# A three-layer interaction network: Strassen's scheme on twelve chunks a block instead of eight

### Which function is being tuned?

```python
# r_inputs [2048, 39, 16]; W0 [39*39, 128]; W1, W2 [64*39, 128]; all float32
x0 = prev = inputs
for i, f in enumerate([128, 128, 128]):
    h = prev.shape[1]
    Wr = Ws[i].reshape(h, M, f)
    z = relu(einsum('bhk,bmk,hmf->bfk', prev, x0, Wr) + bs[i][None, :, None])
    results.append(z[:, :64])
    prev = z[:, 64:]
pooled = sum(concatenate(results, axis=1), axis=-1)
return pooled @ W_lin
```

### What was edited?

A third pair of tiles, (5, 6), joins Strassen's scheme, so that twelve of layer 1's chunks a block are in it; the chunks that follow the last pair and are done by halves become three instead of four. The half chunk T1 is laid out over 128 partitions and 512 columns, from two new buffers (`x_t1`, `prev_t1`; ScalarE fills the latter), and in layer 2 it comes as the sixth run instead of the first. The channel sums are folded by DMA down to 64 columns (4 steps for layers 0 and 1, 3 for layer 2) and VectorE only weighs them. The leftovers' `x_rep_s` shares the buffer of the third `more`; their product moves into layer 2 of the even blocks, and their load waits for `more_used`.

```diff
-    PAIR_TILES = [(1, 2), (3, 4)]
-    FOUR = 2 * len(PAIR_TILES)
-    FOUR_AT = 2, 10
+    PAIR_TILES = [(1, 2), (3, 4), (5, 6)]
+    SIX = 2 * len(PAIR_TILES)
+    SIX_AT = 2, 10
...
-    RUNS_PAIRED = [(0, 1), (1, 1), *((p, 2) for p in range(2, 14, 2)), (14, 1), (15, 1), (16, 2), (18, 2)]
+    RUNS_PAIRED = [(0, 1), (1, 1), *((p, 2) for p in range(2, 16, 2)), (16, 1), (17, 1), (18, 2)]
-    BY_HALF = 16
+    BY_HALF = 17
+    RUNS2 = [*RUNS[1:T1_AT + 1], RUNS[0], *RUNS[T1_AT + 1:]]
...
+        x_rep_s = more[:, len(PAIR_TILES) - 1, :, :].rearrange("p n c -> p (n c)")
...
                     if u == 0:
                         sp.wait_ge(split_used, j + 2)
+                        sp.wait_ge(more_used, i * 2 - 1)
                         load_left([i + 2, i + 3])
...
-                if layer == 2 and t == T1:
-                    k = slice(HALF * u, HALF * u + HALF)
-                    mul = nc.vector.tensor_tensor(left2[k, :], old[k, :], new[k, :], ALU.mult)
+                if t == T1:
+                    to = left2[:, u, :] if layer == 2 else prod[:, s, 0:BANK]
+                    mul = nc.vector.tensor_tensor(to, prev_t1[:], x_t1[:, u, :], ALU.mult)
...
                     products1_paired(i, u, j + u, j, i * (2 * CH))
                     mix(i, u)
-                    if u == U - 1:
-                        product_left(j * U + (1 + U))
-                    channel_sum2(i - 2, folded=i * 32 - 32)
                     products0(i + 1)
-                    channel_sum01(i - 1, 1 - u, folded=i * 32 - 32)
-                    products2(i, u, i * (2 * CH) + CH)
+                    weigh_folded01(i - 1, 1 - u, i * (16 * FOLDS01) - 16 * FOLDS01)
+                    weigh_folded2(i - 2, i * (16 * FOLDS2) - 16 * FOLDS2)
+                    if u == 0:
+                        products2(i, u, i * (2 * CH) + CH, range(TAIL_RUNS))
+                        product_left(i + (1 + U))
+                        products2(i, u, i * (2 * CH) + CH, range(TAIL_RUNS, NR))
+                    else:
+                        products2(i, u, i * (2 * CH) + CH)
...
-                quarter(acc0[low, u, 0, q2], s6[1], diff[:, 1, :], stop=(a == 1))
-                quarter(acc0[up, u, 0, q2], s6[0], diff[:, 0, :], stop=(a == 1)).then_inc(more_used, 1)
+                quarter(acc0[low, u, 0, q2], s6[1], diff[:, 1, :])
+                quarter(acc0[up, u, 0, q2], s6[0], diff[:, 0, :])
+                half = QTR // 2
+                quarter(acc0[low, u, 0, BANK - QTR:BANK - half], s6[2], diff[:, 2, 0:half], stop=(a == 1))
+                quarter(acc0[up, u, 0, BANK - half:BANK], s6[2], diff[:, 2, half:QTR], stop=(a == 1)).then_inc(more_used, 1)
...
+            def spread_t1(h, acc, layer, u):
+                k = slice(HALF * (h ^ u), HALF * (h ^ u) + HALF)
+                return nc.scalar.activation(prev_t1[k, :], acc[HALF:P, h, :], ACT.Relu,
+                                            bias=bias[HALF:P, layer:layer + 1])
```

More of the change, by code:

```diff
@@ L45, in cin_kernel @@
     RUN_OF = [n for n, (_, w) in enumerate(RUNS) for _ in range(w)]
+    T1_AT = 5
+    RUNS2 = [*RUNS[1:T1_AT + 1], RUNS[0], *RUNS[T1_AT + 1:]]
+    RUN_OF2 = [next(n for n, (p, w) in enumerate(RUNS2) if p <= pos < p + w) for pos in range(CH)]
     NR = len(RUNS)
@@ L92, in cin_kernel @@
     assert RUN_OF[TAIL] == TAIL_RUNS and all((CH + TAIL + p) % RING + w <= RING for p, w in RUNS_LAST)
-    assert sorted(ORDER_PAIRED) == list(range(CH)) and all(p % RING + FOUR <= RING for p in FOUR_AT)
+    assert sorted(ORDER_PAIRED) == list(range(CH)) and all(p % RING + SIX <= RING for p in SIX_AT)
     with ExitStack() as ctx:
@@ L119, in cin_kernel @@
         x_seed = sb("x_seed", [P, NB])
-        x_rep_s = sb("x_rep_s", [P, BANK])
         x_rot_s = sb("x_rot_s", [P, BANK])
-        x_bc = sb("x_bc", [P, U, T + 2, NB])
+        x_bc = sb("x_bc", [P, U, T + 1, NB])
+        x_t1 = sb("x_t1", [P, U, BANK])
         prev = [[sb(f"prev{l}{a}", [P, NB]) for a in range(2)] for l in (1, 2)]
+        prev_t1 = sb("prev_t1", [P, BANK])
         prod = sb("prod", [P, RING, NB])
-        diff = sb("diff", [P, 2, QTR])
-        more = sb("more", [P, 2, 2, QTR])
-        mixed = diff
+        diff = sb("diff", [P, len(PAIR_TILES), QTR])
+        more = sb("more", [P, len(PAIR_TILES), 2, QTR])
+        x_rep_s = more[:, len(PAIR_TILES) - 1, :, :].rearrange("p n c -> p (n c)")
+        sum01, sum2 = more[:, 0, 0, 0:BB], more[:, 0, 0, BB:2 * BB]
+        mixed = diff[:, 0:2, :]
         w0m_sb = prod[:, RING - 1, 0:(C0 + 1) * F].rearrange("p (c f) -> p c f", f=F)
@@ L285, in load_bc_t1 @@
             def load_bc_t1(i, u, loaded):
-                src = rows_of(i, M - 1, [[0, P], [1, NB]])
-                sp.dma_start(x_bc[:, u, T1, :], src).then_inc(loaded, 16)
+                for h in range(NH):
+                    k = HALF * (h ^ u)
+                    src = rows_of(i, M - 1, [[0, HALF], [1, BANK]], BANK * h)
+                    sp.dma_start(x_t1[k:k + HALF, u, :], src).then_inc(loaded, 16)
             def load_bc_groups(i, u, groups):
@@ L401, in product @@
                 s = (phase + pos) % RING
-                old, new = prev[layer - 1][a], x_bc[:, u, t, :]
-                if layer == 2 and t == T1:
-                    k = slice(HALF * u, HALF * u + HALF)
-                    mul = nc.vector.tensor_tensor(left2[k, :], old[k, :], new[k, :], ALU.mult)
+                old = prev[layer - 1][a]
+                if t == T1:
+                    to = left2[:, u, :] if layer == 2 else prod[:, s, 0:BANK]
+                    mul = nc.vector.tensor_tensor(to, prev_t1[:], x_t1[:, u, :], ALU.mult)
                 elif w == 2:
@@ L408, in product @@
                     mul = nc.vector.tensor_tensor(prod[:, s:s + w, :], twice, x_bc[:, u, t:t + w, :], ALU.mult)
[L409 to L412, removed]
                 else:
-                    mul = nc.vector.tensor_tensor(prod[:, s, :], old[:], new, ALU.mult)
+                    mul = nc.vector.tensor_tensor(prod[:, s, :], old[:], x_bc[:, u, t, :], ALU.mult)
                 mul.then_inc(prod_ready, 1)
@@ L468, in more_products @@
             def more_products(i, a):
-                s = FOUR_AT[a] % RING
+                s = SIX_AT[a] % RING
                 n1, n2 = slice(BANK, BANK + QTR), slice(BANK + QTR, NB)
                 dve.wait_ge(more_used, i * 2 + (a - 3))
-                dve.wait_ge(prod_ready, i * (2 * NR) + RUN_OF_PAIRED[FOUR_AT[a] + FOUR - 1] + 1)
-                nc.vector.tensor_tensor(diff[:], prod[:, s:s + FOUR:2, n1], prod[:, s:s + FOUR:2, n2],
+                dve.wait_ge(prod_ready, i * (2 * NR) + RUN_OF_PAIRED[SIX_AT[a] + SIX - 1] + 1)
+                nc.vector.tensor_tensor(diff[:], prod[:, s:s + SIX:2, n1], prod[:, s:s + SIX:2, n2],
                                         ALU.subtract).then_inc(diff_ready, 1)
                 dve.wait_ge(diff_ready, i * 2 + (a - 3))
-                second = prod[:, s + 1:s + FOUR:2, BANK:NB].rearrange("p k (n c) -> p k n c", c=QTR)
-                twice = diff[:].rearrange("p k (o c) -> p k o c", o=1).to_broadcast([P, 2, 2, QTR])
+                second = prod[:, s + 1:s + SIX:2, BANK:NB].rearrange("p k (n c) -> p k n c", c=QTR)
+                twice = diff[:].rearrange("p k (o c) -> p k o c", o=1).to_broadcast([P, len(PAIR_TILES), 2, QTR])
                 nc.vector.tensor_tensor(more[:], second, twice, ALU.add).then_inc(more_ready, 1)
@@ L516, in mix @@
                 dve.wait_ge(chunk_used, i * (2 * CH) + (RING + BY_HALF))
-                nc.vector.tensor_tensor(acc1[:, 1, :], acc1[:, 1, :], mixed[:].rearrange("p n c -> p (n c)"),
+                nc.vector.tensor_tensor(acc1[:, 1, :], acc1[:, 1, :], mixed.rearrange("p n c -> p (n c)"),
                                         ALU.add).then_inc(mix_added, 1)
             def products2(i, u, first, part=range(NR), last=False, phase=CH):
-                runs = RUNS_END if last else RUNS
+                runs = RUNS_END if last else RUNS2
                 for n in part:
@@ L526, in products2 @@
                         dve.wait_ge(left_half_ready, 1)
[L527 to L530, removed]
+                    elif pos in (0, 1, 11):
+                        dve.wait_ge(prev_ready[1], i * 2 + (1 if pos == 1 else 2))
                     if pos > 0:
@@ L535, in channel_sum, with channel_sum01 @@
             def channel_sum(total, res):
-                return nc.vector.tensor_reduce(total[:], res.rearrange("p (k b) -> p b k", b=BB),
+                return nc.vector.tensor_reduce(total, res[:].rearrange("p (k b) -> p b k", b=BB),
                                                mybir.AxisListType.X, ALU.add)
[L540 to L545, removed]
+            def channel_sum01(i, a, n):
+                dve.wait_ge(res01_ready, i * 2 + 3)
@@ L546, in channel_sum01 @@
                 dve.wait_ge(pooled01, i + 1)
[L547 to L549 removed]
+                channel_sum(sum01, res01[a]).then_inc(sum01_ready, 1)
```

(97 more changed lines are left out.)

78 lines of the change are left out of this document (36 added, 42 removed).

### What did one profiled run look like?

How to read it: one execution, slowest core, us unless ns; L and a number is a source line. 1 busy time by engine, 2 the same in 40 slices (tenths; PEclk the granted TensorE clock), 3 DMA queues, 4 the chain that set the end, 5 groups by cost and what they waited for, 6 DMA issues and landing times.

```text
span 1968.6 us, 29931 instructions
## 1 busy us (share of the span) xinstructions
PE 1962.8 (100%) x10304; PEld 739.1 (38%) x10304; DVE 1912.1 (97%) x1445; ACT 586.7 (30%) x717; POOL 154.5 (8%) x186
## 2 busy tenths in 40 slices
PE   9999999999999999999999999999999999999999
PEld 3333343333333333333343333333333333333333
DVE  8989999999999999999999999999999999999988
ACT  2333223332133322333222332223332133322332
POOL 1001000010100100001000010010100100000000
DMA  7999988788977889778798777987778977789720
GB/s 179 189 194 186 188 174 169 162 171 175 191 165 158 175 167 199 168 154 175 159 207 169 154 173 162 195 183 157 168 159 183 192 160 166 164 175 197 149 43 1
DMA packets 122523, 327.45 MB, mean 166 GB/s; under 512 B 24529, under 2 KB 43370, under 8 KB 122501
## 3 DMA queue, kind: packets, MB, share of 16 engines
q1 hardware_dynamic: 97539, 303.05, 71.2%
q0 software_dynamic: 24192, 23.87, 7.8%
q10 hardware_dynamic: 770, 0.23, 0.1%
HBM read 303.11 MB, written 0.01 MB: 154 GB/s over the span
## 4 chain that ended last, share of the span: by engine, by line
PE 97%; DVE 2%; DMA 0%; issue 0%; ACT 0%; ACTq 0%; DVEq 0%
PE acc L845 37%; PE acc L722 23%; PE acc L921 20%; PE acc L850 11%; PE acc L910 2%; PE acc L714 2%; DVE prod L408 1%; PE acc L789 1%; PE acc L935 1%; PE acc L928 1%; DMA bias<-b 0%; DVE prod L414 0%; PE acc L729 0%; ACT prev L1043 0%; ACTq L1141 0%
## 5 line engine op out<-in xcount | busy, mean ns | idle before, releaser
L408 DVE TENSOR_TENSOR prod<-prev,x_bc 128x2048 f32<-128x2048 f32 x511 | 1139.7, 2283 | 11.1 <-PE acc L722 9.4
L845 PE MATMUL acc<-prod,w_sb 128*64 128x512 f32 x3360 | 748.4, 593 | 0.0
L921 PE MATMUL acc<-prod,w_sb 128*64 128x512 f32 x1064 | 462.4, 593 | 0.1
L845 PEld LDWEIGHTS acc<-prod,w_sb 128*64 128x64 f32 x3360 | 237.3, 137 | 442.4 <-issue 391.4
L928 PE MATMUL acc<-prod,w_sb 128*64 128x512 f32 x840 | 384.3, 593 | 0.0
L722 PE MATMUL acc<-x_rot,w_sb 128*64 128x512 f32 x1240 | 277.5, 593 | 0.0
L1090 ACT ACTIVATE diff<-acc 64x256 f32<-64x256 f32 x56 | 21.3, 380 | 735.3 <-PE acc L850 735.0
L921 PEld LDWEIGHTS acc<-prod,w_sb 128*64 128x64 f32 x1064 | 143.9, 137 | 248.3 <-issue 193.5
L414 DVE TENSOR_TENSOR prod<-prev,x_bc 128x1024 f32<-128x1024 f32 x193 | 230.0, 1218 | 1.5
L381 DVE TENSOR_TENSOR x_rot<-x_rot,x_rep 128x1024 f32<-128x1024 f32 (+1 forms) x186 | 214.5, 1222 | 1.3 <-issue 0.3
L1014 ACT ACTIVATE prev<-acc,bias 32x1024 f32<-32x1024 f32 x140 | 155.1, 1108 | 3.1 <-DVE prod L408 0.9
(11 more groups left out here) (100 smaller groups left out, 1246.7 us busy)
## 6 DMA issues: line engine op xcount, KB each, us to landing
x_bc<-x SPq DMA_DIRECT2D x312, 256.0 KB, 15.5
x_bc<-x SPq DMA_DIRECT2D x156, 512.0 KB, 21.4
x_rot<-x SPq DMA_DIRECT2D x155, 312.0 KB
x_rot<-x SPq DMA_DIRECT2D x217, 156.0 KB
x_bc<-x SPq DMA_DIRECT2D x124, 128.0 KB, 11.0
x_rep<-x SPq DMA_DIRECT2D x62, 192.0 KB
x_bc<-x_bc POOLq DMA_DIRECT2D x56, 128.0 KB, 10.1
x_rot<-x SPq DMA_DIRECT2D x124, 44.0 KB
```

The source lines that it names most:

```text
L408: mul = nc.vector.tensor_tensor(prod[:, s:s + w, :], twice, x_bc[:, u, t:t + w, :], ALU.mult)
L845: mm = nc.tensor.matmul(acc1[f, h, :], w[:, f], prod[:, s, BANK * h:BANK * h + BANK], start=False, stop=stop, skip_group_check=closed)
L921: nc.tensor.matmul(acc2[0:HALF, u, :], w, prod[:, s, 0:BANK], start=(pos == 1), stop=False)
```

### How fast was the old version?

| what | before |
|---|---|
| median of 3 runs | 1971.02 us (1970.8 to 1972.3) |
| the profiled execution, its own time | 1970.57 us |
| its span | 1968.6 us |
| TensorE (PE) busy | 1962.8 us |
| VectorE (DVE) busy | 1912.1 us |
| ScalarE (ACT) busy | 586.7 us |
| TensorE's share of the chain that ended last | 97% |
| VectorE reduction of 128x256 / of 128x128 (L537) | 598 to 604 / 286 ns |
| VectorE half-chunk product in layer 1 (L412), two a block | 683 ns each |
| VectorE leftover product (L377) | 692 ns |
| ScalarE copy ahead of `mix` (L1090), two in a row | 0.78 us |
| TensorE layer0_left (L789), once in two blocks | 1.07 us from its start to the next line's |

### Did it help?

The kernel now needs 1.1% more time.

The changed kernel takes 1991.59 us (1990.97 to 1992.93, 4 runs), the kernel before 1971.03 us. The ratio is 1.0106, 95% interval 1.0093 to 1.0118: slower by 20.6 us. The forecast was 1998 us, slower by 27.

The account below looks back on a forecast made before the run. The bound was the dependence ring through TensorE's Strassen products and VectorE's mixing, 61.7 to 61.9 us a block: 0.9 to 1.0 us over the period before, 27 us in all, giving 1998 us, between 1978 and 2010.

Parts of the forecast that it names:

- The mechanism forecast: Third pair delays the last Strassen product by 3.0 us, lengthening the dependence ring through the mixing; slower, chance 0.82.
- The saving on TensorE: Third pair saves two quarter products a block on TensorE: 0.43 us a block, 12 us over 28 paired blocks.
- The ring through the mixing: Last layer-2 products, Strassen products, mixing, next last layer-2 products: from 60.5 us to 61.7 to 61.9 us a block.
- The period before: Time a block of the kernel before the change, taken as 60.9 us.
- VectorE works without a break to the next D: VectorE from mixing's end to the next last layer-2 products: 31.4 us before in the block read, 29.4 us forecast after.
- VectorE's larger diff and more sit ahead of E, where TensorE does not wait for them: VectorE's enlarged operations precede the end of the Strassen products, so their added time does not hold up TensorE.
- VectorE's busy sum: VectorE's total work falls by half a microsecond a block, despite the larger `more`.
- The increased size of `more`: VectorE's `more` operation grows from 1225 ns to an estimated 1.76 us.
- The risk named last: Lesser risk: seven dependent accumulating transfers a block come too late for the weighing and add more time; no chance given.

Follow-up runs that it names:

- the run with the early product: The changed kernel with the first of six layer-0 products (1.22 us) moved from behind the mixing to ahead of it; 1980.91 us, ratio 1.0051.

### Why was the prediction right, and which of its steps failed?

The forecast was 1998 us within 1978 to 2010, slower at 0.82; the kernel took 1991.59 us, 20.6 us more than before. The mechanism forecast holds in the even blocks, which have most of the loss; in the odd blocks a second wait decides, which the forecast did not have. (The loop does two blocks a turn; the even one carries the leftovers' product in its layer 2, the odd one does not.)

The main cause is that VectorE's last products of layer 2 come too late, so that TensorE stands at the end of layer 2. Its layer 2 is 1.88 us longer in each even block and 0.53 in each odd one, 34 us over 14 pairs of blocks; the shorter layers 1 and 0 give 13 back. Two cycles of dependences make the products late, and in each block the longer one decides:

- Even blocks, 26 of the 34 us: the cycle through the mixing. The third pair of tiles puts two more chunks ahead of the last Strassen product, the mixing (VectorE's combining of the partial sums) waits for that product, and from there VectorE works without a wait, 29.5 us, to the last products of the next layer 2. One reduction more just behind the mixing lengthened TensorE's layer 2 here by 0.98 us, and just ahead of the mixing by nothing. One product of 1.22 us moved from behind the mixing to ahead of it shortened it by 0.79 us, 10.7 us in all.
- Odd blocks, 7 of the 34 us: the cycle through the ring of eight product buffers. VectorE may start the run of positions 8 and 9 of layer 2 only when TensorE has done layer 2's first chunk. From there VectorE needed 13.35 us to the end of the last run of products before the change, just what TensorE's pace allows. The change put the half chunk's product (0.69 us) behind this point, which makes 13.97. VectorE waits 0.35 us at this point in each odd block, and in no even one. Taking the third pair out, or moving the 1.22 us product, left layer 2 here at 17.88 us; with the small product ahead of the point as well it was 17.36.

In the even blocks the second cycle stands close behind the first, since there the leftovers' product (0.69 us) lies behind the same point too, which makes 14.57 us. With the third pair taken out TensorE's layer 2 fell there only to 17.57 us, not to the 16.48 of before, and the kernel still took 1992.03 us. With the two small products then moved ahead of the point and nothing else altered it took 1968.93 us. So 23.1 us is the price of their place in a kernel with two pairs. It is not their share of the 20.6 us. To move them alone in the changed kernel was not tried; since VectorE waits at that point only 0.35 us in every second block, an estimate of what this would give back is 0.35 x 14 = 5 us. With the 1.22 us product moved too it gave 11.6 us, 1980.91 to 1969.28.

Point by point:

- The saving on TensorE was forecast at 0.43 us a block, 12 us. Layers 1 and 0 are 0.48 us shorter a block than before (44.55 + 43.11 less 43.98 + 42.72, halved), 0.40 less than in the kernel with two pairs otherwise alike: 11 us. Right.
- The ring through the mixing was forecast to lengthen to 61.7 to 61.9 us a block. Measured between mixings it is 61.47 us (61.82 and 61.12). From the last products of layer 2 to the last Strassen product it took 27.7 us in an odd block (forecast 27.8), from there to the end of the mixing 3.9 (forecast 4.0). Right as a mechanism.
- The period before was read as 60.9 us, from one block. The blocks alternate there too, 61.16 and 60.33 us between mixings, 60.75 in the mean. The forecast set a ring averaged over both kinds of block against the period of one. By the measured means the loss is 61.47 - 60.75 = 0.72 us a block, 20 us, where the forecast had 27: both terms were off in size.
- The step that failed is "VectorE works without a break to the next D" (the time at which the last products of layer 2 are delivered), for the odd blocks. VectorE had lost its reductions and half of a product ahead of this run and, where it had not waited for a ring buffer in layer 2 before, ran into that wait. The prediction counted the half chunk's product only as 0.5 us saved, and the leftovers' product as moved free of charge. This cost the forecast little, by luck: it put VectorE's way from the mixing to its last products at 29.4 us on average, and measured it is 29.36 us with the wait and 29.52 without.
- "VectorE's larger diff and more sit ahead of E, where TensorE does not wait for them" (E is the end of the Strassen products): right. A further reduction of 1077 ns just ahead of the mixing cost 0.3 us, the same one just behind it 21.1 us.
- VectorE's busy sum was to fall by half a microsecond a block; it fell by 24.9 us, 0.9 a block.
- The increased size of `more` was put at 1.76 us; it took 1758 ns. The Trainium skill, "VectorE: DVE Perf Modes", section on the TRN2 errata, has a float32 tensor_tensor of N columns at (N + 151) / 0.96 ns; for 1536 columns an estimate by this formula is 1757 ns, and the trace agrees.
- The risk named last, seven dependent folding transfers too late for the weighing: it did not come, VectorE waited 1.1 us for them in the whole run.

The sum of the runs: from before to two pairs with the products well placed -2 us (1970.65 to 1968.93, within the interval of no change, and with the rest of the change in it); the products behind the ring buffer's wait +23.1; the third pair -0.4 (1992.03 to 1991.59), made of 11 us saved on TensorE and 11 us lost by the later mixing. The last two are read from TensorE's stages and from the run with the early product, not from runs of their own. Taken in another order the same runs give the two cycles other shares, since removing one leaves the other in its place.

The Trainium skill, "Perfetto Trace Analysis", section Optimization Strategy, says that a gap that repeats can mean too little room for the next tile. By this rule the ring of eight is too short, and the trace with the third pair taken out agrees as far as the wait goes, 1.83 and 3.06 us in each pair of blocks; but 23 us came back with the same eight buffers, by putting work into the wait instead of behind it. A longer ring was not tried.

### What carries over to other kernels?

When two engines are both about full, look for every cycle of dependences between them and add up each by itself, also those that do not bind yet: saving work ahead of a wait on a buffer frees nothing, and an operation that is moved from ahead of such a wait to behind it costs nearly its full length each time, where that wait decides (0.54 and 1.14 us here for one and two products of 0.69 us). To find out whether a stretch is on the cycle, put one operation of known length into it, once ahead of and once behind the supposed turning point. When a suspected cause is taken out and the time stays, it need not be innocent: a second cycle may stand close behind. Compare the stages of the two kernels then, and not only their totals; here layer 2 had fallen by 0.79 us in a pair of blocks and layers 1 and 0 had grown by 0.82.

### What did the runs show that had not been expected?

TensorE's busy sum hid the waiting: 1965.9 us of a span of 1990.8, 3 us more than before, though its work had shrunk, since short waits between matmuls appear only in part as idle (19.1 us at layer 2's matmuls, by the groups after, where its layer 2 is 34 us longer in all). The length of a stage from first matmul to first matmul showed it at once.

Blocks alternate exactly: 61.82, 61.12, 61.82 us to the end of the loop, so that a mean over both hides which ring binds in which.
